# Two attention layers on one core: the heads of the first layer in pairs on the two partition halves

## What was changed

Heads are taken two at a time, one on partitions 0 to 63, the other on 64 to 127. A step (`i`) scores 128 queries of both heads: three terms of 64 rows for each head, issued in turn, into four banks. Keys and queries are projected for a whole pair, 128 output rows by 512 columns; their weights are laid out for it in the preparation (ScalarE and VectorE write them in four pieces a group instead of one). The banks have fixed roles: 0 to 3 scores, 4 and 5 turned tiles, 6 the mix, 7 projections and statistics. A turned tile holds 256 queries of one head as before, so turning one head's tiles waits for two steps' scores.

```diff
-        slot = ctx.enter_context(nc.psum_tensor("slot", [P, 2, 2 * HALF], F32))
-        turn = ctx.enter_context(nc.psum_tensor("turn", [P, 2, 2, QU], F32))
-        mix = ctx.enter_context(nc.psum_tensor("mix", [P, 2, HALF], F32))
+        ps = ctx.enter_context(nc.psum_tensor("banks", [P, 8, HALF], F32))
+        TURN, MIX, PROJ = 4, 6, 7
+        V_BANKS = (PROJ, MIX, TURN, TURN + 1)
...
+        PROJ_STEPS = (2, 3, 5, 6)
+        STATS_AT, MEANS_AT, VARS_AT, COEF_AT, NORM_AT, NEXT_AT = 4, 23, 24, 24, 25, 30
...
         @block.tensor
+            def project(b, g, n):
...
                 for kt in range(KT):
...
+                    mm = three(nc, ps[:, PROJ], w_qk[:, which, 0, kt], w_qk[:, which, 1, kt],
                                n_hi[:, kt, cols], n_lo[:, kt, cols], kt == 0, kt == KT - 1)
...
+                def scores(i):
+
+                    g, t = i // JT, i % JT
+                    qs = slice(t * P, (t + 1) * P)
+                    if t == 0:
+                        pe.wait_ge(proj_read, b * ITEMS + (item_number(g, 3) + 1))
+                    if i > 0:
+                        pe.wait_ge(exp_done, b * (2 * STEPS) + 2 * i)
+                    elif not (isinstance(b, int) and b == 0):
+                        pe.wait_ge(out_added, b * KT - 2)
+                    own = (slice(0, HD), slice(HD, P))
                     for half in range(2):
                         cols = slice(half * HALF, (half + 1) * HALF)
-                        out = slot[:, r.slot(("S", u, t)), cols]
-                        nc.tensor.matmul(out, q_st[:, h % 2, at:at + P], k_hi[:, h % 2, cols], start=True, stop=False)
-                        mm = nc.tensor.matmul(out, q_st[:, h % 2, at:at + P], k_lo[:, h % 2, cols],
-                                              start=False, stop=True)
-                    mm.then_inc(slot_full, 1)
+                        terms = ((q_hi, k_hi), (q_hi, k_lo), (q_lo, k_hi))
+                        for n, (q, k) in enumerate(terms):
+                            for e in range(2):
+                                mm = nc.tensor.matmul(ps[:, 2 * e + half], q[own[e], g % 2, qs], k[own[e], g % 2, cols],
+                                                      start=(n == 0), stop=(n == 2))
+                                if half == 1 and n == 2:
+                                    mm.then_inc(s_full, 1)
...
+                def mix_item(n):
+
+                    c, a = n // TURNS, n % TURNS
+                    h = 2 * (c // JT) + c % 2
+                    pe.wait_ge(turn_lo, b * BANKS + (n + 1))
+                    if n == 0:
+                        pe.wait_ge(v_read, b * JT + JT)
+                    elif a == 0:
+                        pe.wait_ge(mix_read, b * STEPS + c)
...
+                def turn_and_mix(c, a):
+                    turn_item(c, a)
+                    if TURNS * c + a >= BEHIND:
+                        mix_item(TURNS * c + a - BEHIND)
+
+                scores(0)
+                project_v(range(0, 4))
+                scores(1)
+                project_v(range(4, JT))
+                for i in range(LAG, STEPS + LAG):
+                    c = i - LAG
+                    if i < STEPS:
+                        scores(i)
+                    turn_and_mix(c, 0)
+                    turn_and_mix(c, 1)
+                    turn_and_mix(c, 2)
+                    for g, n in items_at(i, last):
+                        item(g, n)
...
+                    turn_and_mix(c, 3)
+                for n in range(BANKS - BEHIND, BANKS):
+                    mix_item(n)
+                for m in range(3):
                     project_out(m, range(PAIRS - 1))
-                for m in range(2):
+                for m in range(3):
                     project_out(m, [PAIRS - 1])
-                for m in range(2, KT):
-                    project_out(m, range(PAIRS))
+                project_out(3, range(PAIRS))
...
         @block.scalar
+                for i in range(LAG, STEPS + LAG):
+                    c = i - LAG
+                    turn_his(c, 0)
+                    turn_his(c, 1)
+                    if i < STEPS:
+                        exponentials(i, 0)
+                        exponentials(i, 1)
+                    turn_his(c, 2)
+                    if c >= 1:
+                        sides(c - 1)
+                    for g, n in items_at(i, last):
+                        item_hi(b, g, n)
+                    turn_his(c, 3)
+                    if c >= 4 and c % 4 == 0:
+                        half_his(c // 4 - 1)
...
         @block.vector
+                for i in range(LAG, STEPS + LAG):
+                    c = i - LAG
+                    if i < STEPS:
+                        maxima(i, 0)
+                    turn_los(c, 0)
+                    if i < STEPS:
+                        maxima(i, 1)
+                    turn_los(c, 1)
+                    if i < STEPS:
+                        inverses(i)
+                    turn_los(c, 2)
+                    for g, n in items_at(i, last):
+                        item_lo(b, g, n)
...
+                    turn_los(c, 3)
```

More of the change, by code:

```diff
@@ L198, in hi @@
                     act.wait_ge(stored[g % 2], 16 * (g // 2))
-                nc.scalar.activation(both[:, g % 2, :, 0, :], raw[:, g % 2], ACT.Copy).then_inc(hi_done, 1)
+                if g >= PAIR_GROUPS:
+                    nc.scalar.activation(both[:, g % 2, :, 0, :], raw[:, g % 2], ACT.Copy).then_inc(hi_done, 1)
+                    return
+                for h in range(4):
+                    done = nc.scalar.activation(in_pairs(g, h, 0), of_head(g, h), ACT.Copy)
+                done.then_inc(hi_done, 1)
             hi(0)
@@ L218, in lo @@
                 dve.wait_ge(hi_done, g + 1)
-                nc.vector.tensor_tensor(both[:, g % 2, :, 1, :], raw[:, g % 2], f(both[:, g % 2, :, 0, :]),
-                                        ALU.subtract).then_inc(lo_done, 1)
+                if g >= PAIR_GROUPS:
+                    nc.vector.tensor_tensor(both[:, g % 2, :, 1, :], raw[:, g % 2], f(both[:, g % 2, :, 0, :]),
+                                            ALU.subtract).then_inc(lo_done, 1)
+                    return
+                for h in range(4):
+                    done = nc.vector.tensor_tensor(in_pairs(g, h, 1), of_head(g, h), f(in_pairs(g, h, 0)), ALU.subtract)
+                done.then_inc(lo_done, 1)
             lo(0)
@@ L407, in sem @@
             return ctx.enter_context(nc.semaphore(name))
-        U = HEADS * UNITS
-        TILES_KEPT = 6
+        STEPS = PAIRS * JT
         LAG = 2
         BEHIND = 3
+        BANKS = TURNS * STEPS
+        KEPT = 6
+        ITEMS = 4 * PAIRS + 2
+        PRE = 4
+        HALVES = 2 * PAIRS
+        UNITS_ALL = STEPS // 2
+        K_SLOT, Q_SLOT = 0, 1
         w_qk = sb("w_qk", [P, 2, 2, KT, P], F32R)
@@ L455, in attend_heads, with items_at, item_number, cols_of @@
         mix_added = sem("mix_added")
[L456 to L486, removed]
+        half_hi = sem("half_hi")
+        half_lo = sem("half_lo")
+        out_full = sem("out_full")
+        out_added = sem("out_added")
+        PROJ_STEPS = (2, 3, 5, 6)
+        STATS_AT, MEANS_AT, VARS_AT, COEF_AT, NORM_AT, NEXT_AT = 4, 23, 24, 24, 25, 30
+        def items_at(i, last):
+            g, t = i // JT, i % JT
+            if i >= NEXT_AT:
+                return [] if last else [(PAIRS, i - NEXT_AT)]
+            if g + 1 < PAIRS and t in PROJ_STEPS:
+                return [(g + 1, PROJ_STEPS.index(t))]
+            return []
+        def item_number(g, n):
+            if g == 0:
+                return n
+            return PRE + 4 * (g - 1) + n + (2 if g == PAIRS else 0)
+        MEANS_ITEM, VARS_ITEM = PRE + 12, PRE + 13
+        def cols_of(n):
+            return slice((n % 2) * HALF, (n % 2 + 1) * HALF)
         def x_count(b, k):
@@ L535, in body @@
                     load_x(b, last, i)
-                sp.wait_ge(slot_full, r.full(b, ("V", JT // 2 - 1)))
+                sp.wait_ge(v_full, b * JT + JT)
                 for c in range(4):
                     load_vo(c, W_O, o_loaded)
[L539 to L551, removed]
+                after_items(K_SLOT, 1)
+                after_items(Q_SLOT, 1)
+                sp.wait_ge(norm.tiles, b * KT + (KT + 1))
+                load_x(b, last, 2)
+                after_items(K_SLOT, 2)
+                sp.wait_ge(norm.tiles, b * KT + (KT + 2))
+                load_x(b, last, 3)
+                after_items(Q_SLOT, 2)
+                sp.wait_ge(norm.tiles, b * KT + (KT + 3))
+                load_x(b, last, 0)
+                if not last:
+                    after_items(K_SLOT, 3)
+                sp.wait_ge(norm.tiles, b * KT + 2 * KT)
+                load_x(b, last, 1)
+                if not last:
+                    after_items(Q_SLOT, 3)
                 for i in range(2, KT):
@@ L589, in project_qk @@
```

(153 more changed lines are left out.)

402 lines of the change are left out of this document (134 added, 268 removed).

## The computation

```python
def layer0(x):                       # B, C = 8, 512; 8 heads of 64 channels; N = 1024
    n = group_norm(x, 32 groups) * gn_w + gn_b
    q, k, v = split(qkv_w @ n)       # for each head, 64 channels each
    attn = softmax(q.T @ k / sqrt(512))      # 1024 x 1024 for each head
    o = v @ attn.T
    return out_w @ o + out_b + x
def layer1(x):                       # one head of 512 channels
    h = group_norm(x) * scale + bias
    return x + wp @ attention(wq @ h + bq, wk @ h + bk, wv @ h + bv) + bp
```

## Where the time went without the edit

| what | value |
|---|---|
| time before, median of 3 | 3737.74 us (3731.87 to 3745.61) |
| the profiled execution | 3744.86 us, span 3743.0 us |
| TensorE matmuls busy | 3520.5 us (94%) |
| VectorE, ScalarE, GpSimd busy | 60%, 54%, 27% |
| granted TensorE clock | 0.984 |
| ScalarE copy of a turned tile, pt_hi (128x512) | 592 ns |
| VectorE split of a turned tile, pt_lo (128x512) | 685 ns |
| ScalarE copies of q and k in a step (64x256) | 0.36, 0.38 and 0.42 us |
| ScalarE copies side and o_mid (64x256) | 0.38 us each |

### One profiled run, no edit

How to read it: one execution, slowest core, us unless ns; L and a number is a source line. 1 busy time by engine, 2 the same in 40 slices (tenths; PEclk the granted TensorE clock), 3 DMA queues, 4 the chain that set the end, 5 groups by cost and what they waited for, 6 DMA issues and landing times. The chain is left out here.

```text
span 3743.0 us, 65284 instructions
## 1 busy us (share of the span) xinstructions
PE 3520.5 (94%) x22656; PEld 3088.2 (83%) x22656; DVE 2233.3 (60%) x3810; ACT 2027.5 (54%) x3921; POOL 993.7 (27%) x820
## 2 busy tenths in 40 slices
PE   6999999999899899999999999979999999999999
PEld 4888788788788788878878878868888898988888
DVE  3687588487478568658748748853444434444342
ACT  2688488388488568758848848842221222212211
POOL 1234144134233323413413423330110101101100
PEclk8999999999999999999999999999999999999999
DMA  6111211301210311121131131021211212111101
GB/s 261 55 35 46 91 39 38 107 30 35 91 52 30 103 41 35 49 94 35 40 103 34 31 100 42 24 102 35 68 46 57 69 34 68 51 63 62 52 23 34
DMA packets 83097, 224.85 MB, mean 60 GB/s; under 512 B 6592, under 2 KB 39488, under 8 KB 80960
## 3 DMA queue, kind: packets, MB, share of 16 engines
q1 hardware_dynamic: 82752, 220.38, 17.6%
HBM read 176.31 MB, written 44.04 MB: 59 GB/s over the span
## 5 line engine op out<-in xcount | busy, mean ns | idle before, releaser
L922 POOL TENSOR_SCALAR probs<-probs,inverse 128x1024 f32<-128x1024 f32 x512 | 577.5, 1128 | 1307.0 <-DVE inverse L851 1303.9
L750 ACT ACTIVATE probs<-slot,neg_max 128x1024 f32<-128x1024 f32 x512 | 571.1, 1115 | 447.9 <-DVE neg_max L845 443.5
L855 DVE TENSOR_TENSOR pt_lo<-turn,pt_hi 128x512 fp32r<-128x512 f32 x1024 | 691.5, 685 | 92.2 <-ACT pt_hi L756 89.2
L640 PE MATMUL turn<-tables,probs 128*128 128x128 f32 x4096 | 629.5, 276 | 39.4 <-DVE pt_lo L855 38.7
L845 DVE TENSOR_REDUCE neg_max<-slot 128x1 f32<-128x1024 f32 x512 | 622.8, 1216 | 28.2 <-PE slot L397 14.3
L756 ACT ACTIVATE pt_hi<-turn 128x512 fp32r<-128x512 f32 x1024 | 590.1, 592 | 28.1 <-PE turn L640 18.5
L640 PEld LDWEIGHTS turn<-tables,probs 128*128 128x128 f32 x4096 | 470.3, 140 | 162.3 <-DVE pt_lo L855 77.2
L655 PE MATMUL mix<-pt_hi,vt 128*128 128x256 f32 x2048 | 494.7, 323 | 0.2 <-DVE pt_lo L855 0.2
L628 PE MATMUL slot<-k_hi,q_st 128*128 128x512 f32 x1024 | 429.5, 419 | 59.2 <-ACT probs L750 29.8
L655 PE MATMUL mix<-pt_lo,vt 128*128 128x256 f32 x2048 | 410.2, 282 | 0.0
L629 PE MATMUL slot<-k_lo,q_st 128*128 128x512 f32 x1024 | 405.1, 396 | 0.0
(11 more groups left out here) (135 smaller groups left out, 6973.1 us busy)
## 6 DMA issues: line engine op xcount, KB each, us to landing
x_in<-x SPq DMA_DIRECT2D x120, 512.0 KB, 3.7
w_qk<-w_split_dram SPq DMA_DIRECT2D x64, 512.0 KB, 3.6
w_vo<-w_split_dram SPq DMA_DIRECT2D x64, 512.0 KB, 4.9
probs<-x SPq DMA_DIRECT2D x32, 512.0 KB, 4.3
x<-probs SPq DMA_DIRECT2D x32, 512.0 KB, 5.9
y<-x SPq DMA_DIRECT2D x32, 512.0 KB, 4.1
out<-y SPq DMA_DIRECT2D x32, 512.0 KB, 2.9
w_split_dram<-w_split SPq DMA_DIRECT2D x4, 2048.0 KB, 11.0
```

Source lines behind the costliest of these rows:

```text
L640: mm = nc.tensor.transpose(turn[:, a % 2, jj, t * P:(t + 1) * P], probs[:, (TILES * u + t) % TILES_KEPT, (2 * a + jj) * P:(2 * a + jj + 1) ...
L750: nc.scalar.activation(probs[:, k, :], slot[:, r.slot(("S", u, t)), :], ACT.Exp, bias=neg_max[:, k:k + 1], accum_out=total[:, k:k + 1]).th ...
L855: nc.vector.tensor_tensor(pt_lo[:, a], turn[:, a % 2], f(pt_hi[:, a]), ALU.subtract).then_inc(turn_lo, 1)
L922: nc.gpsimd.tensor_scalar(probs[:, k, :], probs[:, k, :], inverse[:, k:k + 1], 1.0, ALU.mult, ALU.mult).then_inc(probs_ready, 1)
```

## Forecast, written ahead of the run

The circle between TensorE and the other engines, or TensorE's issue in projection steps, was to bound the turning steps: 20 us more an image, 12 back at its end, net 8, 64 for eight; 3800 us, range 3665 to 4060.

## Measured

The edit cost 15.0% of the run time.

The changed kernel takes 4296.52 us (median of 4; 4293.35 to 4301.82), the kernel before 3735.93 us. The ratio is 1.150, 95% interval 1.147 to 1.152: slower by 561 us, and 237 us over the upper end of my range.

The account below looks back on a forecast made before the run.

Parts of the forecast that it names:

- the trace of the circle: Chain from one step's scores through turned tiles, exponentials, copies and mix to the next scores: 7.9 us without a projection.
- The sum of thirty: First layer's turning steps of one image: fourteen of 8.4 and sixteen of 7.9 us give 244 us, 20 more than before.
- The row halves run side by side: Score matmuls on TensorE: 12 of half height, two at once, take 1.4 us a step instead of 1.9, 0.5 less.
- The dearer case: Score matmuls on TensorE: if the halves don't run together, 1.4 us more in each step, kernel some 4130 us.
- The image's end: After the turning steps: four projection pieces of 1.5 us fewer, scores, values and output start earlier, 12 us back an image.
- The rival: Circle closes at 7.2 us because copies overlap its waits, end's gain stays: 3660 us; faster was given 0.28.

## Afterwards

### Why the prediction was wrong

I forecast slower, 3800 us with a range of 3665 to 4060; the kernel took 4296.5 us against 3735.9. The direction was right, the size was a ninth of it: 64 us where 561 came.

**The main cause** is one wait that I left out, and the lower clock behind it. With six tiles of probabilities kept, the second exponential of every odd step overwrites a tile that TensorE turns in that same step, so it waits for the step's fourth turned tile, and with it the third copy, the two copies out of the mix's one bank, the mix and the next scores. TensorE then idles for 2.58 us and in most of these steps goes on at the lower clock. Most odd steps took 10.8 to 12.1 us (11.2 to 12.8 with a projection) beside even ones of 8.0 to 8.4. With a seventh tile alone the kernel took 3942.8 us instead of 4296.5; with a seventh tile and a few added matmuls that keep TensorE from idling, 3851.6 us. So these two, the wait and the clock behind it, make 445 of the 561 us. The wait cost this much because the two copies out of the mix's bank stood behind it: with six tiles and the wait left in, but these copies moved ahead of the second exponential, the kernel took 3937.4 us. The single bank by itself is not the cause, since the kernels with a seventh tile have one too.

**The step that failed** is the trace of the circle, the chain from one step's scores to the next: it had two exponentials of 1.1 us, the second waiting only for the second maximum, done 4.5 us after the scores. The trace followed one step and took it for all thirty, and put the wait for a free tile at nothing. It holds in even steps, where the second exponential starts 1.09 us after the first. In odd steps it starts 2.4 us after it, and up to 4.3 us where a projection stands ahead of the fourth turned tile. The wait's formula in the changed kernel, `TURNS * (2 * ((i - 3) // 2) + e + 1)` turned tiles for the exponential of step `i` and head `e`, alternates with the step, and it had to be worked out for both.

**The clock** was no term at all of the sum; I took 0.23 us for 512 columns throughout. In most odd steps pairs of score matmuls stand 0.43 us apart after the 2.58 us of idle time, and the mean granted clock of the thirty steps is 0.89 where it was 1.00. With ten added matmuls in each odd step, no wait removed, the kernel took 4128.0 us: the clock alone cost 169 us. With a seventh tile alone the clock still fell in some steps after 1.27 us of idle time, which cost 91 us there (3942.8 to 3851.6). The Trainium skill, in "TensorE: Matmul & The Clock Gate", section "What's actually happening", says that the throttled state is the default and activity releases it, with a clock of either 1.2 or 2.4 GHz. The two distances for 512 columns fit these two levels: by an estimate from them they come to 0.43 us at 1.2 GHz, as measured, and to 0.21 us at 2.4 GHz, near the measured 0.23.

**The circle itself** was right in its steps. I had put a step without a projection at 7.9 us and one with it at 8.4. With both disturbances removed (3851.6 us) most steps were 8.0 and 8.4. The sum of thirty, 244 us against the 242.8 measured, agrees partly by luck. A window of thirty steps holds only 29 whole ones and the start of the last, for which my step times give 236.7 us; the same slip gave me 7.45 us for a step before, where the whole steps took 7.58. And three steps near the image's end, in which the next image is normalised, took 9.8, 9.4 and 9.0 us, a term of some 4 us that I left out. The circle is one of the order of the pieces: with the two copies out of the mix bank between the exponentials and seven tiles the kernel took 3806.1 us. That is still 72 us over the kernel before. Of the 14.9 us by which the 29 steps of an image are longer there, 8.0 stand in the last eight, where the next image is normalised.

**The row halves run side by side**, as I assumed: a pair of 64-row matmuls of 512 columns takes the 0.23 us of one with 128 rows, so a step's scores cost some 1.5 us instead of 1.9. The dearer case that I had named, halves that don't run together and 1.4 us more in each step, did not come. The Trainium skill says in "TensorEngine Tiling (Array Packing)", section "Key Properties", that tiles work independently and that a change of tiling mode drains the engine; the first agrees. For the second the trace has 0.34 us from the last pair of scores to the first turned tile, where pairs stand 0.23 apart: about 0.1 us, as I put it without a row to show it. The gain was real, but in a step without a projection it saves nothing, because there TensorE's work doesn't set the step.

**The image's end** gained less than I forecast: it took 75.0 us against 80.2, where I had 12 us less. That is 7 us an image, 54 in all, about the distance between 3800 and the 3851.6 us that the kernel takes with the wait and the clock taken care of.

**The rival** that I named for the other side, a circle of 7.2 us and 3660 us for the kernel, was not seen in any step of this order, none of which took under 7.9 us. Its sum doesn't come out either: sixteen steps of 7.2 and fourteen of 8.4 with the end's 12 us give some 3715 us, so the time that it stood for lay inside my range, and not below it.

### What to carry to other kernels

A buffer count has to be checked against the step in which the slot's last reader runs, for each residue of the step number: a wait on something from this same step makes the order of the engines one chain, and an average step hides it. When a change lets TensorE idle in every step or two, as for the 1.27 and 2.58 us here, price the work behind the idle time at the lower clock too; a few matmuls without use show in one run what the clock costs. And taking work off TensorE in a stage is worth nothing where the exchange with the other engines sets the step, least of all when it is bought with the spare banks that let them overlap.

### What the hardware showed that I had not expected

TensorE's clock was low after short idle times: after 2.58 us in most odd steps of the changed kernel, and with seven tiles after 1.27 us before a mix, behind which pairs of score matmuls stood 0.43 us apart and the step's granted clock was 0.82. It did not follow each of them: in the changed kernel two odd steps of the image shown kept a clock of 1.00 with the same 2.58 us, and so did even steps with 1.54 us. Ten matmuls of 512 columns, whose results nobody reads, put into each of the longer gaps made the kernel 169 us faster.
